# Convolution: the pixels left and right of a block on 84 partitions, one matmul for them

## What was changed

The side tile `xl` holds in place of 128 partitions only the 84 with pixels that a kernel of 7x7 reaches: 14 pixel rows (8 of the block and 3 above and 3 below) times 6 columns. Its corner rows come from the neighbouring block rows of the same tile. One matmul per part on 96 columns then replaces three on 96, 36 and 36, so that 12 matmuls per channel and strip stand where there were 18. The tile is filled in three steps one behind the other: own lines, the lines that wrap around, and the corners. A second tap tile `ts` for the sides is prepared in the first stage, stored to DRAM and fetched per chunk with 14 transfers for each group of 8 channels. The main taps have a pitch of 19 in place of 22. The fetch of the second tap group moves ahead of the wraps, and in the first chunk the first two groups are fetched ahead of all strips. For the first strip VectorE normalises two of the five pieces. The tap preparation moves to a later tile of the first stage, and a table load for Exp and Ln is written out behind ScalarE's wait for the magnitude.

```diff
@@ first_stage: constants and taps
-PITCH = BW + 2 * R
+PITCH = BW + R
...
+SIDE = 2 * R
+SROW = 2 * SIDE
+SPAN = 2 * TAPS + BH - 1
...
+        side = sb("su_side", [C, 2, SIDE, SPAN, 2, SIDE], F16)
...
+            sp.dma_start(d["side"], side[:, :, :, :, :, :].rearrange("c h i t k u -> c (h i t k u)")).then_inc(flat_out, 16)
...
-                if n == 2:
+                if n == NT - 2:
                     kernel_parts()
...
+            pool.memset(side[:, :, :, :, :, :], 0.0).then_inc(side_ready, 1)
...
+                for i in range(R):
+                    near, far = side[:, h, i, TAPS:2 * TAPS], side[:, h, R + i, TAPS:2 * TAPS]
+                    pool.tensor_copy(near[:, :, :, R - 1 - i:R], taps[:, :, :, PITCH - TAPS:PITCH - TAPS + i + 1])\
+                        .then_inc(side_ready, 1)
+                    pool.tensor_copy(far[:, :, :, R:SIDE - i], taps[:, :, :, PITCH - R + i:PITCH]).then_inc(side_ready, 1)
...
+    ROWS_IN = BH + 2 * R
+    SIDES_P = ROWS_IN * SIDE
+    OWN = R * SIDE
+    CORNER = R * SIDE
...
@@ -1109,13 +1129,16 @@
         raw = [sb(f"cv_raw{j}", [P, XP, WB, CCH]) for j in range(PIECES)]
 
         xc = [sb(f"cv_xc{s}", [P, 2, XR, WB, CCH], F16) for s in range(2)]
-        xl = [sb(f"cv_xl{s}", [P, 2, XR, WB, CCH], F16) for s in range(2)]
+
+        xl = [sb(f"cv_xl{s}", [SIDES_P, 2, XR, WB, CCH], F16) for s in range(2)]
+        ts = [sb(f"cv_ts{g}", [SIDES_P, TG, 2, BH * 2, 2, R], F16) for g in range(TGS)]
         tk = [sb(f"cv_tk{g}", [P, TG, 2, WROWS, 2, PITCH], F16) for g in range(TGS)]
         h = [sb(f"cv_h{s}", [P, SUB, P]) for s in range(2)]
         soft = sb("cv_soft", [P, SUB, P])
         cp = [ctx.enter_context(nc.psum_tensor(f"cv_cp{s}", [P, EG, BH, 2, BW], F32)) for s in range(EGS)]
 
         raw_in = [sem(f"cv_raw_in{j}") for j in range(PIECES)]
+        own_in = [sem(f"cv_own_in{s}") for s in range(2)]
         xl_in = [sem(f"cv_xl_in{s}") for s in range(2)]
         tk_in = [sem(f"cv_tk_in{g}") for g in range(TGS)]
         stored = [sem(f"cv_stored{s}") for s in range(2)]
...
@@ -1143,86 +1169,131 @@
                 v = v.rearrange("(a h) m b c -> h m a (b c)", h=BH).rearrange("h m a x -> (h m) a x")
                 sp.dma_start(raw[j][:, :, :, :].rearrange("p a b c -> p a (b c)"), v).then_inc(raw_in[j], 16)
 
+            LINE = XR * WB * CCH
+
+            def flat(x):
+                return x[:, :, :, :, :].rearrange("p h a b c -> p h (a b c)")
+
             def sides(q, s):
                 k = s % 2
-                sp.wait_ge(zeroed, 1 if k == 0 else TGS + 2)
                 hold(sp, low_ready, q * (STRIPS * PIECES) + ((s + 2) * PIECES), sp_passed)
                 for r in range(R):
-                    for m, far, near in ((r, (0, WB - 1, 1, WB), (WB - 1, WB, 0, 1)),
-                                         (BW - R + r, (1, WB, 0, WB - 1), (0, 1, WB - 1, WB))):
-
-
-                        to = xl[k][m:m + (BH - 1) * BW + 1:BW].rearrange("p h a b c -> p (h a) b c")
-                        of = xc[k][m:m + (BH - 1) * BW + 1:BW].rearrange("p h a b c -> p (h a) b c")
-                        for t0, t1, f0, f1 in (far, near):
-                            sp.dma_start(to[:, :, t0:t1, :].rearrange("p a b c -> p a (b c)"),
-                                         of[:, :, f0:f1, :].rearrange("p a b c -> p a (b c)")).then_inc(xl_in[k], 16)
+                    for i, m, shift in ((r, BW - R + r, CCH), (R + r, r, -CCH)):
+                        to = flat(xl[k])[OWN + i:OWN + i + (BH - 1) * SIDE + 1:SIDE]
+                        of = flat(xc[k])[m:m + (BH - 1) * BW + 1:BW]
+                        sp.dma_start(to[:, :, max(shift, 0):LINE + min(shift, 0)],
+                                     of[:, :, max(-shift, 0):LINE - max(shift, 0)]).then_inc(own_in[k], 16)
+
+            def wraps(q, s):
+
+                k = s % 2
+                hold(sp, own_in[k], q * (STRIPS // 2 * OWN_DMAS * 16) + (s // 2 * OWN_DMAS + OWN_DMAS // 2) * 16, sp_passed)
+                for r in range(R):
+                    for i, m, t, f in ((r, BW - R + r, 0, WB - 1), (R + r, r, WB - 1, 0)):
+
+
+                        to = xl[k][OWN + i:OWN + i + (BH - 1) * SIDE + 1:SIDE]
+                        of = xc[k][m:m + (BH - 1) * BW + 1:BW]
+                        sp.dma_start(to[:, :, :, t, :].rearrange("p h a c -> p (h a) c"),
+                                     of[:, :, :, f, :].rearrange("p h a c -> p (h a) c")).then_inc(own_in[k], 16)
+
+            def corners(q, s):
+
+                k = s % 2
+                hold(sp, own_in[k], q * (STRIPS // 2 * OWN_DMAS * 16) + (s // 2 + 1) * (OWN_DMAS * 16), sp_passed)
+                line = WB * CCH
+                for to, of, shift in ((0, OWN + (BH - R) * SIDE, line), (OWN + BH * SIDE, OWN, -line)):
+                    sp.dma_start(flat(xl[k])[to:to + CORNER, :, max(shift, 0):LINE + min(shift, 0)],
+                                 flat(xl[k])[of:of + CORNER, :, max(-shift, 0):LINE - max(shift, 0)]).then_inc(xl_in[k], 16)
 
             def kernels(q, g):
 
-                sp.wait_ge(zeroed, g + 2)
+                sp.wait_ge(zeroed, g + 1)
                 hold(sp, group_done, q * (STRIPS * GPS) + (g + 1) * (TG // EG), sp_passed)
                 for hm in range(BH):
                     taps = bass.AP(d["flat"].tensor, q * (CCH * 2 * FLAT) + g * TG * 2 * FLAT,
                                    [[1, BW], [FLAT, TG * 2], [1, TAPROWS]])
                     sp.dma_start(tk[g][hm * BW:(hm + 1) * BW, :, :, BH - 1 - hm:BH - 1 - hm + TAPS]
                                  .rearrange("p c h r k u -> p (c h) (r k u)"), taps).then_inc(tk_in[g], 16)
+                part = SIDE * SPAN * SROW
+                for a in range(ROWS_IN):
+                    taps = bass.AP(d["side"].tensor, q * (CCH * 2 * part) + g * TG * 2 * part + a * SROW,
+                                   [[SPAN * SROW, SIDE], [part, TG * 2], [1, BH * SROW]])
+                    sp.dma_start(ts[g][a * SIDE:(a + 1) * SIDE].rearrange("p c h x i r -> p (c h) (x i r)"), taps)\
+                        .then_inc(tk_in[g], 16)
 
             sp.sem_inc(group_done, GPS)
-            def chunk(q, last):
+
+            def chunk(q, first, last):
 
                 for s in range(STRIPS):
                     if not (last and s == STRIPS - 1):
                         for j in range(PIECES):
                             load(q, s + 1, j)
-                            if s == 0 and j == 1:
+                            if s == 0 and j == 1 and not first:
                                 kernels(q, 0)
                     sides(q, s)
+                    if s == 0 and not first:
+                        kernels(q, 1)
+                    wraps(q, s)
+                    corners(q, s)
                     if s == 0:
-                        for g in range(1, TGS):
+                        for g in range(2, TGS):
                             kernels(q, g)
 
             for j in range(PIECES):
                 load(0, 0, j)
-            with sp.Fori(0, NCC - 1) as q:
-                chunk(q, False)
-            chunk(NCC - 1, True)
+            for g in range(2):
+                kernels(0, g)
+            chunk(0, True, False)
+            with sp.Fori(1, NCC - 1) as q:
+                chunk(q, False, False)
+            chunk(NCC - 1, False, True)
 
         @block.gpsimd
         def _(pool):
-            with pool.Fori(0, NCC) as q:
+            def strip(q, m, pieces):
                 mean, scale = (b[name][:, ds(q * CCH, CCH)].unsqueeze(1).to_broadcast([P, XP * WB, CCH])
                                for name in ("mean0", "xscale"))
-                with pool.Fori(0, STRIPS) as m:
-                    for j in range(PIECES):
+                for j in range(PIECES):
+                    if j in pieces:
                         flat = raw[j][:, :, :, :].rearrange("p a b c -> p (a b) c")
                         hold(pool, raw_in[j], q * (STRIPS * 16) + (m * 16 + 16), pool_passed)
                         pool.tensor_tensor(flat, flat, mean, ALU.subtract).then_inc(centred, 1)
                         hold(pool, centred, q * (STRIPS * PIECES) + (m * PIECES + (j + 1)), pool_passed)
                         pool.tensor_tensor(flat, flat, scale, ALU.mult).then_inc(scaled, 1)
+                    else:
+                        pool.wait_ge(by_dve, j // 2 * 2 + 2)
+                        pool.wait_ge(scaled, j)
+                        pool.sem_inc(centred, 1)
+                        pool.sem_inc(scaled, 1)
+
+            strip(0, 0, (0, 2, 4))
+            for m in range(1, STRIPS):
+                strip(0, m, range(PIECES))
+            with pool.Fori(1, NCC) as q:
+                with pool.Fori(0, STRIPS) as m:
+                    strip(q, m, range(PIECES))
 
         @block.tensor
         def _(pe):
             def products(k, cl, out):
 
-                t = tk[cl // TG][:, cl % TG]
+                t, edge = tk[cl // TG][:, cl % TG], ts[cl // TG][:, cl % TG]
```

(75 more changed lines are left out.)

## The computation

```
x = x + attention(groupnorm(x))
v = groupnorm(x)                        # 256 x 256 x 128
gate_A = sigmoid(circular_conv7x7(v, gate_A_kernel))    # each channel for itself
gate_B = sigmoid(circular_conv7x7(v, gate_B_kernel))
b      = circular_conv7x7(v, B_kernel) * gate_B
# the transform of the broadcast A kernel is nonzero at 49 pixels only (a corner)
h = eight steps of a scan in log space on softplus(b) and gate_A
x = x + h @ W_out + b_out
```

## The kernel as it stood

| what | value |
|---|---|
| time, median of 3 | 3565.82 us (3553.39 to 3571.83) |
| profiled execution | 3556.32 us, its span 3554.1 us |
| TensorE matmul | 2932.8 us busy, 83% of the span |
| VectorE | 2271.6 us, 64% |
| ScalarE | 2261.7 us, 64% |
| GpSimd | 1697.6 us, 48% |
| mean granted TensorE clock | 0.956 |
| matmuls of the convolution | 4608 with `xc`, 4608 with `xl` |
| GpSimd, centring and scaling of a piece | 3007 ns and 2996 ns, 80 of each |

### Its profile

The page is one execution under the profiler, slowest core; times in us unless marked ns, Lnnn a source line. Parts: engine busy times, 40 slices in busy tenths (PEclk is TensorE's granted clock), DMA queues, the critical chain, the costliest instruction groups (busy, mean ns, idle before and its releaser), DMA issues. The chain is left out here.

```text
span 3554.1 us, 97550 instructions
## 1 busy us (share of the span) xinstructions
PE 2932.8 (83%) x28436; PEld 2381.7 (67%) x28436; DVE 2271.6 (64%) x6897; ACT 2261.7 (64%) x6047; POOL 1697.6 (48%) x1709
## 2 busy tenths in 40 slices
PE   0499969999999999999999999539898999935565
PEld 0244437777777777777777777339898999934454
DVE  5755548888888888888888888655455556312122
ACT  0377758888888888888888888425555555512122
POOL 0255534444444444444444444367576666023344
PEclk9999989999999999999999999769999999968899
DMA  7555523333333333333333333294847566176654
GB/s 319 188 198 203 203 79 76 76 76 76 77 77 76 76 77 76 76 76 76 76 76 76 76 77 77 70 149 142 144 149 159 140 161 156 60 277 251 244 196 181
DMA packets 606956, 454.60 MB, mean 128 GB/s; under 512 B 310849, under 2 KB 525358, under 8 KB 595502
## 3 DMA queue, kind: packets, MB, share of 16 engines
q1 hardware_dynamic: 598446, 349.59, 38.2%
q10 hardware_dynamic: 8352, 102.76, 7.3%
HBM read 267.49 MB, written 171.11 MB: 123 GB/s over the span
## 5 line engine op out<-in xcount | busy, mean ns | idle before, releaser
L847 ACT ACTIVATE at_p<-at_p,at_top 128x256 f32<-128x256 f32 x2048 | 1018.5, 499 | 263.0 <-DVE at_top L760 240.0
L760 DVE CUSTOM_DVE_ANT_0 at_p<-at_s,nbias 128x256 f32<-128x256 f32 x2048 | 754.1, 415 | 276.7 <-issue 147.9
L1224 PE MATMUL cv_cp<-cv_tk,cv_xc 128*128 128x96 f16 (+1 forms) x4608 | 691.6, 259 | 98.6 <-DMA cv_xl<-cv_xc 58.9
L1224 PE MATMUL cv_cp<-cv_tk,cv_xl 128*128 128x36 f16 (+1 forms) x4608 | 622.2, 220 | 0.4 <-issue 0.4
L1224 PEld LDWEIGHTS cv_cp<-cv_tk,cv_xc 128*128 128x128 f16 x4608 | 549.2, 157 | 91.2 <-issue 90.1
L890 POOL TENSOR_TENSOR at_rb<-at_rec,half 128x256 f32<-128x256 f32 x256 | 157.7, 616 | 901.8 <-DVE at_rec L775 901.8
L1224 PEld LDWEIGHTS cv_cp<-cv_tk,cv_xl 128*128 128x128 f16 x4608 | 565.1, 154 | 13.9 <-issue 11.0
L680 PE MATMUL at_ptp<-ident,at_p 128*128 128x128 f32 x4096 | 532.5, 273 | 1.9 <-ACT at_pt L855 1.3
L680 PEld LDWEIGHTS at_ptp<-ident,at_p 128*128 128x128 f32 x4096 | 469.8, 141 | 31.3 <-ACT at_p L847 2.8
L847 ACT ACTIVATION_READ_ACCUMULATOR at_p<-at_p,at_top 128x1 f32 x2048 | 385.5, 188 | 0.0
L665 PE MATMUL at_s<-at_qk 32*128 32x256 f32 x4096 | 293.3, 398 | 85.3 <-ACT at_gate L839 84.2
(11 more groups left out here) (163 smaller groups left out, 5522.7 us busy)
## 6 DMA issues: line engine op xcount, KB each, us to landing
cv_raw<-x_halo SPq DMA_DIRECT2D x80, 512.0 KB, 6.7
st_x<-in_x_dram ACTq DMA_DIRECT2D x8, 4096.0 KB, 18.5
zn_transposed<-no_z SPq DMA_DIRECT2D x128, 256.0 KB, 2.1
at_znt<-zn_transposed SPq DMA_DIRECT2D x256, 128.0 KB, 2.2
at_x<-in_x_dram SPq DMA_DIRECT2D x512, 64.0 KB
x_rows<-at_x SPq DMA_DIRECT2D x512, 64.0 KB
x_halo<-at_x SPq DMA_DIRECT2D x512, 64.0 KB
hidden<-cv_h ACTq DMA_DIRECT2D x32, 1024.0 KB, 4.5
```

The source lines that it names most:

```text
L760: last = dve.tensor_tensor_reduce(out=probs[u % 2][:, h, j, :], in0=s_ps[h][:, j, :], in1=b["nbias"][:, j, h, :], scale=1.0, scalar=3.0e38 ...
L847: last = act.activation(row, row, ACT.Exp, scale=-1.0, bias=top[u % 2][:, j, h:h + 1], accum_out=tot[u % 2][:, j, h:h + 1])
L1224: last = nc.tensor.matmul(to, blocks, taps, start=last is None, stop=(high == 1 and arow == 2 and side == 1))
```

## Measured

The kernel now needs 2.1% more time.

The changed kernel takes 3638.17 us (median of 4, 3634.86 to 3639.16), the kernel before 3564.64; the ratio is 1.021, 95% interval 1.0191 to 1.023. The forecast was 3480 us. The profiled execution's span is 3633.1 us against 3554.1.

A forecast was written before the change was run, and what follows sets the result against it. VectorE's chain was to bound strips at 37 us, 144 us less over 16 strips; minus 78 given back plus 10 at the start, about 76, rounded up to 85: 3480 us, 3420 to 3540.

The forecast's parts named there:

- 29 us per strip of 12 matmuls: Convolution, TensorE: dropping 6 of 18 matmuls per channel, mostly small ones, cuts its work from 41.9 to 29 us per strip.
- VectorE's floor of 37 us: Convolution: VectorE takes over, 26 us of operations plus 10.5 us waiting for ScalarE, 37 us per strip in order.
- 3 us per strip: Convolution: cost taken for side lines now going through three transfers one after another, given back from the gain.
- 1.32 us for each of the five low parts: VectorE's chain per strip: five low splits of 1.32 us each, counted in its 26 us of operations.
- 10 us at each chunk boundary: Three chunk boundaries: side taps fetched in many small pieces cost 10 us each, given back from the gain.
- 78 for all of it: Convolution: 3 us per strip and 10 us at each of three chunk boundaries, 78 us given back together.
- Its own way to the other side: Corner transfers and side taps hold TensorE 6 us per strip, 25 per chunk, clock falling; 3575 us; chance within 0.5% 0.05.
- The first stage stays: Stage ahead of the convolution: no change in its time, so nothing added to the sum.
- Sharing the first strip brings 10 us: Start of the convolution: sharing the first strip brings perhaps 10 us of gain.

## Looking back

### Why the prediction was wrong

**Main cause.** The new transfers for the side pixels cost more than the six matmuls gave. With 12 matmuls per channel and the old one-step side transfers the kernel took 3512.3 us, 53 less than before; the change, with as many matmuls and its own transfers, took 3638.2 (some 6 us of the difference lie in the start, below). Two parts were measured by leaving them out of the changed kernel: the side taps of the last three chunks cost 64 us, wraps and corners 116 us. They were not left out together, and as both stand in one queue at the boundaries they can't simply be added.

**Right: TensorE's own work.** The forecast of 29 us per strip of 12 matmuls was met: at the full clock 268 matmuls in 20 us make 28.7. In the waits the granted clock fell to 0.50, and in the 4 us after one such strip's start (mean clock 0.62) 38 matmuls ran in place of 56, a loss of 1.3 us; the clock is a small part.

**Right in place, not reached: VectorE's floor of 37 us.** TensorE waited for VectorE at intervals of 36 to 38 us with wraps and corners left out, and of 36 us with the old transfers. The changed kernel's inner strips stayed above it.

**Wrong: "3 us per strip" for the side lines.** The step took the three transfers in a row for a small addition to VectorE's 37 us. They close a loop of their own: a strip's first groups are interleaved with the splitting of the next strip, so the next side lines start 18 us after the strip does, and own lines, wraps and corners then take 26 us (10.7, 7.1 and 7.9). Their sum is 44 us, and inner strips took 42.8 on average, 5.8 above the floor in place of 3. Before, the side lines started 22.7 us after a strip (2859.02 after 2836.37 us) and one step, 16 us ahead of the first strip, stayed hidden under TensorE's 42 us of matmuls. Two runs changed the loop: without wraps and corners strips fell to VectorE's chain, and with all parts split ahead of the first group the side lines started 11 us after the strip, inner strips took 39.0 us and the kernel 3606.4. That is less than hoped, since with the loads right ahead of them own lines took 12 to 16 us.

Part of the 18 us is slower splitting. The forecast counted 1.32 us for each of the five low parts; in the changed kernel's trace they took 2.01 on average. The two rows are from one strip, the first while GpSimd was idle (two parts), the second while it centred and scaled:

```profile
2899.62 2.35 DVE L1329 TENSOR_TENSOR cv_xc<-cv_raw,cv_xc 128x1024 f16<-128x1024 f32 x2
2912.43 2.80 DVE L1329 TENSOR_TENSOR cv_xc<-cv_raw,cv_xc 128x1024 f16<-128x1024 f32 x1
```

Over the whole trace the median is 1.2 us beside an idle GpSimd and 2.9 beside one at work throughout, 30 of 80 parts where it was 12 before. No run moved GpSimd's work, so the link is not tested.

**Wrong: 10 us at each chunk boundary.** The last and first strips around a boundary took 127 us together on average, 53 more than two strips at 37. The queue carries 56 side-tap transfers of 18 KB there, beside 32 for the main taps, and the side lines of the next strip come behind them. Moving one of the four fetches behind the corners changed nothing (3638.9 us), since the second strip still waited for the whole queue; leaving the side taps out gave 21 us per boundary, and the two strips still took 108 us, 34 above the floor, with main taps and the three steps in the same queue. What the side taps cost goes more with the pieces of 192 bytes, or their bytes, than with the number of transfers: with a quarter of both in as many transfers, 41 of the 64 us came back. That splits the kernel's time and not the queue's: at the first boundary the fetches still held the queue for 26 of 37 us with a quarter left, and without them main taps, wraps and loads took some 15 us longer to issue. The Trainium skill, page "DMA: Bandwidth & Descriptors", section "Rules for kernel authors", says that transfers under 64 KB pay mostly overhead and should be merged. The trace agrees in the size of the cost: 56 transfers, 1.03 MB, cost 21 us of the kernel's time per boundary, just under 50 GB/s.

**The sum.** Sixteen strips at 37 us are 592 us, and the convolution took 809. Of the 217 between, the three boundaries hold 160, the eight other inner strips 46 and the first strip of all 17, and the last strip, with no successor to wait for, gives back 6. The forecast had 78 for all of it. Its own way to the other side, 6 us per strip and 25 per chunk for 3575 us, had the price of a strip right and half that of a boundary; it was given little chance.

**Wrong on both sides of it: the start.** "The first stage stays" missed a gain: the convolution's first load came 17 us earlier. Before, VectorE stood still for 21.1 us at the moved tap preparation, until a transfer of the weights and the mask had landed, and the later place leaves 3.6; no run moved it alone.

```profile
DVE wq L172 <- DMA mask<-in_mask_dram: 21.1, 1, 21.1
...
DVE wq L178 <- DMA mask<-in_mask_dram: 3.6, 1, 3.6
```

"Sharing the first strip brings 10 us" missed a loss: from the convolution's first load to its first matmul it took 74.2 us in place of 51.5. Sharing itself brought nothing: the last low part was done 36.3 us after the first load, before 35.1. Another 9 us went to the queue: two tap groups with their 28 side-tap transfers are issued ahead of the first side lines, which left at 2342.7 us, 10 us after the last low part. The last 13 are the three steps, 28 us to the first matmul in place of 16. With the convolution itself (72 us longer) and 1.5 behind it, -17 + 23 + 72 + 1.5 make the 79 us between the two spans.

### What to carry to other kernels

When a change takes work off the busiest engine and adds a step to what feeds it, write down the loop that the step closes, from the event that lets the first transfer start to the matmul that waits for the last, and compare its length with the period wanted; an addition per step hides it. Transfers in one queue are one resource: count what stands ahead of the urgent ones, by what they move as well as by number, since here moving a fetch within the queue only handed its wait on. A stall at the start of a stage is worth a look even when the stage isn't the subject: here the start of the convolution came 17 us earlier.

### What the runs showed of the hardware

The zeroing of a tap tile became slower as the tile became smaller. VectorE's memsets in the trace of the kernel before and of the changed kernel (ns min/median/max, first and last start):

```profile
L1358 DVE MEMSET cv_tk<- x2: 4165/4165/4165, 2349.6 to 2354.7; 128x4928 uint32 x2
```

```profile
L1433 DVE MEMSET cv_tk<- x4: 7152/7152/7152, 2298.4 to 2343.6; 128x8512 f16 x4
```

With a pitch of 22 the tile was written as 4928 words of four bytes in 4.2 us; with the odd pitch of 19 it is written as 8512 half-precision numbers, 7.2 us. The Trainium skill, page "VectorE: DVE Perf Modes", section "Zero memsets can be issued as uint32 (trn2)", says that a memset takes a cycle per element whatever the type, and that 2-byte zeros can be written as words. The two rows agree: the time follows the number of elements, 0.84 ns each in both. Why the smaller tile was not written as words no run here shows; 8512 halves are a whole number of words too.
